# Routed experts of a fused two-layer block: rows that carry their token and expert number, outputs stored in token order block by block, and the expert register loaded one block ahead

## The chip, the cores and the metric

The kernel is one program on one core of a Trainium2 chip. The metric is device time in microseconds (us), from the start of the program to its end. A core has a matrix engine (TensorE, "PE" in the profile, with its weight loads as "PEld"), a vector engine (DVE), a scalar engine (ACT), GpSimd (POOL) and a sync engine (SP) that here only issues transfers. Each engine runs its own list of instructions in order; they wait for one another through counters called semaphores. Transfers (DMA) between HBM and the on-chip memory run beside the engines. In this kernel SP issues the direct ones; those whose rows are picked by a list of indices ("indirect") are issued by POOL.

## The reference, cut to what matters

The input is 16 sequences of 112 tokens with 256 numbers each (1792 tokens), with a context of 375 rows for each sequence. Four sub-layers follow one another, each behind a layer norm and added to x: a 16-head cross attention, a quantised feed-forward layer, a second cross attention (top 32 keys of each row, a state-space filter and a small feed-forward layer), and a layer of experts. The change touches only the last:

```
def _expert(x, Wg, Wu, Wd):
    return jax.nn.silu(x @ Wg.T) * (x @ Wu.T) @ Wd.T
shared = _expert(x, Wg_s, Wu_s, Wd_s)
logits = jnp.einsum('bsh,eh->bse', x, Wr) + rb
probs = jax.nn.sigmoid(logits)
scores, idx = jax.lax.top_k(probs, TOP_K)            # TOP_K = 2 of 8
cw = (jax.nn.one_hot(idx, E_ROUTED, dtype=x.dtype) * scores[..., None]).sum(-2)
out = shared
for e in range(E_ROUTED):
    out = out + cw[..., e:e + 1] * _expert(x, Wg[e], Wu[e], Wd[e])
```

Only two of the eight routed experts have a weight other than zero for a token, so 3584 (token, expert) pairs have to be computed. The inner size of an expert is 512.

## The kernel before

Sequences pass through the first three sub-layers in a software pipeline: orders written out by hand (one long list of calls for each engine) interleave the steps of several sequences. Step names begin with a, b, c, d, e or f for those sub-layers; the number in brackets is the sequence. The last sub-layer has steps that begin with `x_` (layer norm, router and shared expert, in four groups of four sequences) and, behind them, loops over blocks.

**The x stage.** `x_scale(g)` (ACT) writes the normed rows of group g into `ze`. PE turns them (`x_turn`), computes router logits and the shared expert (`x_gate`, `x_up`, `x_down`). DVE picks two experts per token (`x_choose`) and gives each pair a place in a table of rows in HBM, `routed_rows`: each expert has a region there, and the place is the rank of the token within the expert (`x_place`, which writes index lists `ixa` and `ixb`). ACT rounds the rows to 16 bits (`x_rows`), POOL computes the remainder (`x_rows_low`), and both halves lie side by side in `zrow`. `x_scatter(g)` (POOL) then writes the four sequences twice, as eight indirect transfers of 112 rows. The weights of nine experts (one shared, eight routed) come in 27 pieces of 512 KB; each is split by ACT and DVE (`x_weight(n)`) into two 16-bit halves. POOL also computes the low half of the shared expert's hidden values (`x_hidden_low`). `x_table` (DVE) turns the count of rows per expert into a table of 35 blocks of 128 rows: where a block's rows start (`iblk`), which expert's weights it takes (`wblk`), and where each token's two outputs will be found later (`ya`, `yb_`).

**The block loop.** 35 blocks always run. For block b POOL gathers 128 rows into one of three buffers `zb3`. PE turns them with four 16-bit transposes (`turn_rows`), ACT copies the result (`keep_rows`), PE does gate and up (`gate`, `up`, six products of 512 columns each), ACT the SiLU, DVE the product (`times`), PE four transposes of 32-bit data (`turn_hidden`), ACT and DVE split the result in two halves (`hidden_high`, `hidden_low`), PE does the last product in twelve pieces of 256 columns (`expert_out`), DVE copies it out (`keep_out`), and SP stores 128 rows of 1 KB into `routed_outputs`, in block order. PE's order in one turn of the loop is gate(b+1), turn_hidden(b), up(b+1), turn_rows(b+2), expert_out(b). `gate` begins with a `value_load`, which puts the block's weight address from `wblk` into a register of PE.

**The end.** When the last block is stored, POOL gathers the two outputs of every token, as 32 indirect transfers of 112 rows (16 sequences times two). DVE adds them to x with their weights in four groups of four sequences (eight instructions each), and SP stores each group to the output.

The lines that the rows below name in this kernel: L2390 `x_scatter`, L2573 the gather of block rows, L804 the store of block outputs, L2581 the gathers at the end, L807 the store of the result, L800 the expert weights, L1551 `turn_rows`, L1562 to L1564 `gate` and `up`, L1579 `turn_hidden`, L819 to L821 `expert_out` (and other products), L2205 SiLU, L1610 every copy of ACT, L2227 every elementwise step of POOL, L2591, L2594 and L2597 the helpers of DVE, L3768 `keep_out`.

## Time and profile before

| | us |
|---|---|
| median of 3 runs (1515.47 to 1519.85) | 1515.65 |
| the profiled execution | 1515.31 |
| its span in the profile | 1513.5 |
| PE busy | 1328.7 (88%) |
| DVE busy | 1103.2 (73%) |
| ACT busy | 809.5 (53%) |
| POOL busy | 561.4 (37%) |

All times of rows are microseconds from the start of the span. The profiled execution took 1.8 us more than its span. Busy shares are averages over stages with different limits: PE is idle for the last 50 us, in which POOL issues transfers, and nearly full while blocks run.

### The profile page before, as it was taken

To read this page: it belongs to the slowest core of one execution; us is meant where nothing else is said; L and a number is where in the kernel's file an instruction comes from. 1 tells how busy PE (TensorE), PEld (TensorE's weight loads), DVE (VectorE), ACT (ScalarE), POOL (GpSimd) and SP (SyncE) were. 2 spreads that over 40 slices of the span, in tenths; PEclk is the share of its full clock that TensorE was granted. 3 is DMA by queue.
4 is the path that set the end of the run, shared out by engine and by line. 5 is a ranking of instruction groups with operands and counts; after the bars stand their busy time and mean duration, and the time that the engine had idled before them with its cause. 6 is when DMAs were issued, how large, how long until landed. Compare 5 with 4: busy or idle time off the path is not lost. (4 is left out here: it accounts for less than half of the span.)

```text
span 1513.5 us, 29818 instructions
## 1 busy us (share of the span) xinstructions
PE 1328.7 (88%) x10342; PEld 978.4 (65%) x10342; DVE 1103.2 (73%) x2837; ACT 809.5 (53%) x1823; POOL 561.4 (37%) x727
## 2 busy tenths in 40 slices
PE   1798989999999999999999999999677585999950
PEld 1476757777777777777777777777445463555530
DVE  6535397898988989889898888988879764333323
ACT  3555465766757667576675765757347551333310
POOL 2737022333323433334333343332346755111125
PEclk9899789999999999999999999999769777999985
DMA  8600021101011010110101101000032421111114
GB/s 194 186 12 3 4 75 48 37 12 48 1 47 39 11 47 2 47 44 5 48 2 47 48 1 48 2 2 2 0 116 87 165 86 43 49 53 53 49 49 122
DMA packets 80769, 73.19 MB, mean 48 GB/s; under 512 B 15552, under 2 KB 70496, under 8 KB 80624
## 3 DMA queue, kind: packets, MB, share of 16 engines
q1 hardware_dynamic: 75360, 59.23, 13.8%
q0 software_dynamic: 4752, 11.93, 2.6%
q8 instruction: 88, 1.44, 0.4%
q14 instruction: 57, 0.47, 0.1%
q10 hardware_dynamic: 512, 0.11, 0.0%
HBM read 45.33 MB, written 25.94 MB: 47 GB/s over the span
## 5 line engine op out<-in xcount | busy, mean ns | idle before, releaser
L2227 POOL TENSOR_TENSOR arena<-arena 112x256 f32<-112x256 f32 (+7 forms) x528 | 408.0, 783 | 679.3 <-DVE arena L2591 460.7
L1610 ACT ACTIVATE arena<-psum 125x336 f32<-125x336 f32 (+13 forms) x852 | 392.7, 494 | 436.6 <-PE psum L839 149.4
L819 PE MATMUL psum<-arena 128*128 128x112 f16 (+8 forms) x1452 | 376.2, 281 | 38.7 <-POOL arena L2227 15.2
L820 PE MATMUL psum<-arena 128*128 128x112 f16 (+8 forms) x1452 | 372.6, 278 | 0.0
L821 PE MATMUL psum<-arena 128*128 128x112 f16 (+8 forms) x1452 | 370.8, 277 | 0.0
L2597 DVE SCALAR_TENSOR_TENSOR arena<-arena 112x256 f32<-112x256 f32 (+8 forms) x319 | 237.0, 756 | 62.7 <-DMA arena<-routed_outputs,arena 34.0
L819 PEld LDWEIGHTS psum<-arena 128*128 128x128 f16 (+2 forms) x1452 | 170.5, 117 | 116.9 <-issue 82.5
L2594 DVE TENSOR_TENSOR arena<-psum,arena 128x224 f16<-128x224 f32 (+7 forms) x255 | 141.4, 557 | 137.5 <-ACT arena L1610 114.6
L839 PE MATMUL psum<-arena 112*125 112x112 f32 (+2 forms) x1136 | 188.5, 281 | 38.8 <-DVE arena L2594 15.3
L921 PEld LDWEIGHTS psum<-arena 125*112 125x112 f32 x1536 | 176.9, 180 | 39.6 <-issue 26.9
L839 PEld LDWEIGHTS psum<-arena 112*125 112x125 f32 (+2 forms) x1136 | 154.5, 179 | 64.2 <-issue 18.1
L921 PE MATMUL psum<-arena 125*112 125x64 f32 x1536 | 189.2, 262 | 1.5 <-issue 1.5
L821 PEld LDWEIGHTS psum<-arena 128*128 128x128 f16 (+2 forms) x1452 | 168.7, 116 | 30.7 <-issue 2.8
L820 PEld LDWEIGHTS psum<-arena 128*128 128x128 f16 (+2 forms) x1452 | 169.1, 116 | 16.0 <-issue 1.6
L2597 DVE SCALAR_TENSOR_TENSOR arena<-psum,arena 112x256 f32<-112x256 f32 (+4 forms) x183 | 109.8, 601 | 74.5 <-PE psum L821 51.6
L1652 ACT ACTIVATE arena<-psum,arena 112x375 f32<-112x375 f32 x256 | 146.8, 576 | 28.7 <-DVE arena L2721 27.4
L2591 DVE TENSOR_SCALAR arena<-arena 112x1 f32<-112x1 f32 (+8 forms) x471 | 126.8, 273 | 7.2 <-POOL arena L2227 2.2
L2721 DVE TENSOR_REDUCE arena<-psum 112x2 f32<-112x750 f32 x128 | 117.7, 920 | 16.8 <-PE psum L898 15.4
L898 PE MATMUL psum<-arena 64*112 64x375 f32 x512 | 116.4, 532 | 0.1
L2835 DVE MAX8 arena<-arena 112x8 f32<-112x375 f32 x192 | 104.1, 542 | 5.9 <-DVE arena L2845 0.4
L2845 DVE MATCH_REPLACE8 arena<-arena 112x375 f32<-112x375 f32 x192 | 102.1, 532 | 0.3 <-issue 0.3
L830 PE MATMUL psum<-arena 128*128 128x375 f16 (+2 forms) x288 | 98.2, 341 | 0.0
(116 smaller groups left out, 1636.1 us busy)
## 6 DMA issues: line engine op xcount, KB each, us to landing
routed_rows<-arena SPq DMA_DIRECT2D x12, 1280.0 KB, 6.3
arena<-in_e_gate_dram SPq DMA_DIRECT2D x9, 512.0 KB, 4.7
arena<-in_e_up_dram SPq DMA_DIRECT2D x9, 512.0 KB, 4.9
arena<-in_e_down_dram SPq DMA_DIRECT2D x9, 512.0 KB, 5.7
arena<-in_ctx_dram SPq DMA_DIRECT2D x16, 281.2 KB
routed_outputs<-arena SPq DMA_DIRECT2D x35, 128.0 KB, 1.7
arena<-in_L_ffn_w_dram SPq DMA_DIRECT2D x4, 512.0 KB, 5.9
arena<-in_L_xattn_W_dram SPq DMA_DIRECT2D x4, 512.0 KB, 3.7
```

The costliest lines, as they stand in the source:

```text
L819: mm(o, lh[0], rh[0], start=first, stop=False)
L820: mm(o, lh[0], rh[1], start=False, stop=False)
L821: return mm(o, lh[1], rh[0], start=False, stop=last)
L839: i = nc.tensor.transpose(o[:, k * m:(k + 1) * m], x, identf[0:m, 0:m])
L921: n = mm(bank(BK_O, T, DH0, (h % 8) * DH0), PTs[:, h % 2, j * T:(j + 1) * T], V[:, j, h * DH0:(h + 1) * DH0], start=(j == 0), stop=(j == G ...
L1610: return nc.scalar.activation(o, i, ACT.Copy, scale=scale)
L1652: nc.scalar.activation(Pr[:, h % PRR, :], bank(BK_S + h % 2, T, G), ACT.Exp, bias=nmx[:, h:h + 1], accum_out=rsum[:, h:h + 1]).then_inc(a_ ...
L2227: return nc.gpsimd.tensor_tensor(o, a, b, op)
L2591: return V_.tensor_scalar(o, i, a, b, op0, op1) if op1 is not None else V_.tensor_scalar(o, i, a, None, op0)
L2594: return V_.tensor_tensor(o, a, b, op)
L2597: return V_.scalar_tensor_tensor(o, a, s, b, op0, op1, **kw)
L2721: V_.tensor_reduce(nmx[:, 2 * p:2 * p + 2], psum[0:T, BK_S:BK_S + 2, 0:G], AX_X, ALU.max, negate=True).then_inc(a_mx, 1)
```

## The change

Rows go to `routed_rows` as 264 numbers of 32 bits (1056 bytes) instead of 256 high and 256 low halves (1024 bytes). Number 256 is the token number counted from 1 and number 257 the higher of its two expert numbers. So `x_rows` (ACT) and `x_rows_low` (POOL) are gone, `ze` has two buffers, and `turn_rows` does two transposes of 32-bit data; their result is split by `keep_rows` (ACT, high half) and a new step `rows_low` (DVE). A new step `destination` (DVE) computes for the 128 rows of a block where each output goes: the token number, plus 1792 if the row's higher expert is above the expert of this block; row 0 takes those of unused places. POOL stores the block with one indirect transfer by that list. At the end SP loads both outputs of every token with eight direct transfers of 448 rows, and the 32 gathers and the part of `x_table` that served them are gone. PE loads the weight address of block b+2 behind gate(b+1).

```
-            for b in range(NBLK):
-                sp.wait_ge(r_y, r_y_0 + b + 1)
-                sp.dma_start(ys[b * BLK:(b + 1) * BLK, :], yst[b % 2]).then_inc(r_st[b % 2], 16)
+            for k in range(2):
+                sp.wait_ge(r_st[k], 16 * len(range(k, NBLK, 2)))
+            for g in range(NCH):
+                for k in range(2):
+                    first = 1 + k * REG + g * CH
+                    sp.dma_start(yg[k][:, g * CHB:(g + 1) * CHB, :],
+                                 ys[first:first + CH, :].rearrange("(q t) d -> t q d", t=T)).then_inc(f_ld[g], 16)
...
             def turn_rows(b):
                 pe.wait_ge(r_ld[b % 3], 16 * (b // 3 + 1))
-                pe.wait_ge(r_zc, r_zc_0 + b) if b else pe.wait_ge(x_h, x_h_0 + NG * 4)
-                o = psum[0:128, 3, :].bitcast(F16)
-                for k in range(4):
-                    i = nc.tensor.transpose(o[:, k * BLK:(k + 1) * BLK], zb3[b % 3][:, k * 128:(k + 1) * 128], identh)
+                pe.wait_ge(r_zl, r_zl_0 + b) if b else pe.wait_ge(x_h, x_h_0 + NG * 4)
+                for k in range(2):
+                    i = nc.tensor.transpose(bank(3, 128, BLK, k * BLK), zb3[b % 3][:, k * 128:(k + 1) * 128], identf)
...
+            def address(b):
+                at_block[b] = pe.value_load(wblk[0:1, b:b + 1], min_val=0, max_val=(NR - 1) * WE)
+
             def gate(b):
-                pe.wait_ge(r_zc, r_zc_0 + b + 1)
-                at_block[b] = pe.value_load(wblk[0:1, b:b + 1], min_val=0, max_val=(NR - 1) * WE)
+                pe.wait_ge(r_zl, r_zl_0 + b + 1)
...
             for b in range(NBLK):
                 if b + 1 < NBLK:
                     gate(b + 1)
+                if b + 2 < NBLK:
+                    address(b + 2)
                 turn_hidden(b)
...
-                copy(zbT[b % 2], psum[0:128, 3, :].bitcast(F16)[:, 0:512].rearrange("p (k t) -> p k t", k=4)
-                     ).then_inc(r_zc, 1)
+                copy(zbT[b % 2][:, 0:2, :], halves(bank(3, 128, D))).then_inc(r_zc, 1)
...
             def x_scatter(g):
-                pool.wait_ge(x_rl, x_rl_0 + g + 1)
-                pool.wait_ge(x_pos, x_pos_0 + g * 2 + 2)
+                pool.wait_ge(x_z, x_z_0 + STARTS[g + 1])
+                pool.wait_ge(x_pos, x_pos_0 + g * 4 + 4)
...
-            pool.wait_ge(x_yi, x_yi_0 + 2)
-            for k in range(2):
-                pool.wait_ge(r_st[k], r_st_0 + 16 * len(range(k, NBLK, 2)))
-            for q in range(NB):
-                for k, ix in enumerate((ya, yb_)):
-                    nc.gpsimd.indirect_dma_start(yg[k][:, q, :], None, ys,
-                                                 bass.IndirectOffsetOnAxis(ix[:, q:q + 1], 0)
-                                                 ).then_inc(f_ld[q // CHB], 16)
+            def gather(b):
+                if b >= 3:
+                    pool.wait_ge(r_zt, r_zt_0 + b - 2)
+                    pool.wait_ge(r_dx, r_dx_0 + 2 * (b - 2))
+                nc.gpsimd.indirect_dma_start(zb3[b % 3], None, zs,
...
+            def store(b):
+                pool.wait_ge(r_dx, r_dx_0 + 2 * (b + 1))
+                pool.wait_ge(r_y, r_y_0 + b + 1)
+                if b:
+                    pool.wait_ge(r_st[(b - 1) % 2], 16 * ((b + 1) // 2))
+                nc.gpsimd.indirect_dma_start(ys, bass.IndirectOffsetOnAxis(didx[b % 2], 0), yst[b % 2],
+                                             None).then_inc(r_st[b % 2], 16)
+
+            for b in range(3):
+                gather(b)
+            for b in range(NBLK):
+                if b + 3 < NBLK:
+                    gather(b + 3)
+                store(b)
...
+            def destination(b):
+                dve.wait_ge(r_ld[b % 3], 16 * (b // 3 + 1))
+                if b >= 2:
+                    dve.wait_ge(r_st[b % 2], 16 * (b // 2))
+                ts(dtmp[b % 2], zb3[b % 3][:, D + 1:D + 2], eblk[:, b:b + 1], float(REG), ALU.is_gt,
+                   ALU.mult).then_inc(r_dx, 1)
+                dve.wait_ge(r_dx, r_dx_0 + 2 * b + 1)
+                tt(didx[b % 2], dtmp[b % 2], zb3[b % 3][:, D:D + 1], ALU.add).then_inc(r_dx, 1)
+
+            def rows_low(b):
+                dve.wait_ge(r_zc, r_zc_0 + b + 1)
+                tt(zbT[b % 2][:, 2:4, :], halves(bank(3, 128, D)), zbT[b % 2][:, 0:2, :], ALU.subtract).then_inc(r_zl, 1)
...
             for b in range(NBLK):
                 hidden_low(b)
                 if b + 1 < NBLK:
                     times(b + 1)
+                if b + 2 < NBLK:
+                    rows_low(b + 2)
+                destination(b)
                 keep_out(b)
```

The hand-written orders are also rewritten from sequence 13 on. PE does the router of group 3 (`x_turn`, `x_logits`, `x_ranks`) ahead of `x_down` of group 2; DVE does x_place(3) and x_table before the last eight weight pieces and ends with x_weight(26), x_combine(3, 3); POOL does x_scatter(3) before the low halves of group 3.

**POOL, around the last scatters and into the block loop.** In the kernel before, the last scatter stands behind the low halves of group 3, a gather of the block loop has one wait (`a_outputs_transposed`: the rows of an earlier block are turned), and 32 gathers of outputs follow.

```order
527 L2390 DMA routed_rows<-arena 15360x512 [waits context_low_half_cleared,pool_constants_ready]
528 L2390 DMA routed_rows<-arena 15360x512 x7
529 L2227 TENSOR_TENSOR arena<-arena 112x4x256 [waits p_context_high_part]
530 L2227 TENSOR_TENSOR arena<-arena 128x448 [waits a_outputs_high_part] x4
531 L2390 DMA routed_rows<-arena 15360x512 [waits context_low_half_cleared,pool_constants_ready]
532 L2390 DMA routed_rows<-arena 15360x512 x7
...
534 L2573 DMA arena<-routed_rows,arena 128x512 x2
535 L2573 DMA arena<-routed_rows,arena 128x512 [waits a_outputs_transposed] x32
536 L2581 DMA arena<-routed_outputs,arena 112x256 [waits d_mask_loaded_1,d_mask_loaded_0,b_residual_updated]
537 L2581 DMA arena<-routed_outputs,arena 112x256 x31
```

The same place in the changed kernel, where `b_residual_updated` is the semaphore of `destination` and `d_split` that of `keep_out`:

```order
521 L2381 DMA routed_rows<-arena 15360x264 [waits context_low_half_cleared,a_transposed_kept]
522 L2381 DMA routed_rows<-arena 15360x264 x7
523 L2223 TENSOR_TENSOR arena<-arena 128x448 [waits a_outputs_high_part] x3
524 L2381 DMA routed_rows<-arena 15360x264 [waits context_low_half_cleared,a_transposed_kept]
525 L2381 DMA routed_rows<-arena 15360x264 x7
526 L2223 TENSOR_TENSOR arena<-arena 128x448 [waits a_outputs_high_part] x4
...
528 L2562 DMA arena<-routed_rows,arena 128x264 x2
529 L2562 DMA arena<-routed_rows,arena 128x264 [waits b_residual_updated,a_outputs_transposed]
530 L2571 DMA routed_outputs<-arena 3585x256 [waits d_split,b_residual_updated]
531 L2562 DMA arena<-routed_rows,arena 128x264 [waits b_residual_updated,a_outputs_transposed]
532 L2571 DMA routed_outputs<-arena 3585x256 [waits r_outputs_stored_0,d_split,b_residual_updated]
```

The step of the low half of the rows (row 529 before) is gone, the last scatter moved ahead of the low halves of group 3, each gather of the loop has a second wait (for `destination`), a store with two or three waits stands behind it, and the gathers of the end are gone.

**PE, from the gate product of a block to its second product, before:** the register load (TENSOR_LOAD and two register steps) stands directly ahead of the gate product.

```order
7058 L1569 TENSOR_LOAD arena [waits b_gelu_done]
7059 L1569 ISA x2
7060 L1562 ISA [waits b_first_transposed_kept]
7061 L1562 MATMUL psum<-arena 128x512
...
7069 L1564 MATMUL psum<-arena 128x512
7070 L1579 MATMUL psum<-arena 128x128 [waits d_normed,c_context_split]
7071 L1579 MATMUL psum<-arena 128x128 x3
7072 L1562 ISA [waits c_context_split]
```

The same place after:

```order
7060 L1564 ISA [waits b_first_transposed_kept,c_film_in_kept]
7061 L1564 MATMUL psum<-arena 128x512
...
7069 L1566 MATMUL psum<-arena 128x512
7070 L1570 TENSOR_LOAD arena
7071 L1570 ISA x2
7072 L1583 MATMUL psum<-arena 128x128 [waits d_normed,c_context_split]
7073 L1583 MATMUL psum<-arena 128x128 x3
7074 L1564 ISA [waits c_context_split]
```

The load moved behind the six gate products and ahead of `turn_hidden`, and has no wait of its own.

## Rows read from the trace of the kernel before

**Rows 1.** Time order, from the last block output to the end (start, us, engine).
```profile
1461.92 0.42 DVE L3768 COPY arena<-psum 128x256 f32<-128x256 f32 x1 [1.67 <-PE psum L821]
...
1464.82 0.96 POOL L2581 DMA_INDIRECT arena<-routed_outputs,arena  x1 [27.14 <-DMA routed_outputs<-arena]
...
1476.14 3.38 DVE L2597 SCALAR_TENSOR_TENSOR arena<-arena 112x256 f32<-112x256 f32 x8 [13.80 <-DMA arena<-routed_outputs,arena]
...
1506.45 3.38 DVE L2597 SCALAR_TENSOR_TENSOR arena<-arena 112x256 f32<-112x256 f32 x8 [6.71 <-DMA arena<-routed_outputs,arena]
```

**Rows 2.** Chain of waits: POOL after the last store landed.
```profile
1462.37 1.69 DMA routed_outputs<-arena
1464.09 0.73 issue
```

**Rows 3.** Transfers: issues, KB each, median us from issue to landing.
```profile
out_dram<-arena SPq DMA_DIRECT2D x4, 448.0 KB, 3.3
...
arena<-routed_rows,arena POOLq DMA_INDIRECT x35, 2.7
...
routed_rows<-arena POOLq DMA_INDIRECT x32, 3.2
```

**Rows 4.** Stretches: busy us by engine, then PEclk, DMA share, GB/s.
```profile
1217.00:1262.00 45.00, 38.14 (x265) 28.12 (x264) 33.11 (x104) 25.00 (x37) 27.80 (x23) 0.80 0.19 59
...
1284.05:1453.50 169.45, 162.55 (x1057) 99.75 (x1057) 56.82 (x99) 55.53 (x99) 28.36 (x30) 1.00 0.16 50
...
1465.00:1504.00 39.00, 0.00 (x0) 0.00 (x0) 10.03 (x24) 0.00 (x0) 29.55 (x32) 0.52 0.42 124
```

**Rows 5.** Time order, one turn of the block loop.
```profile
1354.01 0.39 PE L1551 MATMUL psum<-arena 128*128 128x128 f16 x4
1354.21 0.69 DVE L2597 SCALAR_TENSOR_TENSOR arena<-psum,arena 128x512 f32<-128x512 f32 x1
...
1354.44 0.60 ACT L1610 ACTIVATE arena<-psum 128x512 f16<-128x512 f16 x1 [0.87 <-PE psum L1551]
...
1354.67 0.94 POOL L2573 DMA_INDIRECT arena<-routed_rows,arena  x1 [4.36 <-PE psum L1551]
...
1355.55 0.27 PE L820 MATMUL psum<-arena 128*128 x1
...
1355.65 0.27 PE L821 MATMUL psum<-arena 128*128 x1
...
1356.14 0.39 PE L1562 MATMUL psum<-arena 128*128 x1 [0.21 <-issue]
...
1357.44 0.60 PE L1579 MATMUL psum<-arena 128*128 128x128 f32 x4
```

**Rows 6.** Instructions by shape: count, busy, mean ns, idle before.
```profile
L1610 ACT ACTIVATE arena<-psum 128x224 f16<-128x224 f32 x64 | 21.4, 356 | 42.9 <-PE psum L839 29.7 <-PE psum L1029 13.2
...
L2594 DVE TENSOR_TENSOR arena<-psum,arena 128x224 f16<-128x224 f32 x64 | 24.6, 384 | 13.4 <-ACT arena L1610 13.4
...
L2594 DVE TENSOR_TENSOR arena<-arena 128x1 f32<-128x1 f32 x8 | 1.3, 163 | 0.3
```

**Rows 7.** Time order, from the last place list to the first block.
```profile
1258.39 0.24 DVE L2591 TENSOR_SCALAR arena<-arena 112x4 int32<-112x4 f32 x2
...
1259.41 0.94 POOL L2390 DMA_INDIRECT routed_rows<-arena  x1 [2.02 <-DVE arena L2591]
...
1268.32 0.94 POOL L2390 DMA_INDIRECT routed_rows<-arena  x1 [0.30 <-issue]
...
1271.76 0.99 POOL L2573 DMA_INDIRECT arena<-routed_rows,arena  x1 [2.49 <-issue]
...
1274.71 0.59 PE L1551 MATMUL psum<-arena 128*128 128x128 f16 x4 [9.40 <-DMA arena<-routed_rows,arena]
```

**Rows 8.** Time order, POOL and DVE during a scatter beside weight pieces.
```profile
1197.87 3.48 DVE L2597 SCALAR_TENSOR_TENSOR arena<-arena 128x1024 f16<-128x1024 f32 x3
...
1198.46 3.71 POOL L2390 DMA_INDIRECT routed_rows<-arena  x1 [0.30 <-issue]
```

681 lines of the change are left out of this document (332 added, 349 removed), and 18 rows, old and new, of the table DRAIN.

## The prediction, written before the changed kernel was run

> **What bounds the kernel now.** I read the time order of the end first, since the engine table shows TensorE at 88% and the last slice shows it idle. The last block output is copied by 1462.34 and the span ends at 1513.5: 51.2 us in which PE does nothing [rows 1, 4]. The store lands 1.69 us after its issue, and 0.73 us later POOL starts the first of 32 gathers [rows 2], one every 1.24 us (0.94 and a gap of 0.30). The first group of eight additions on DVE starts at 1476.14, the last at 1506.45, 3.38 us long; both groups between wait for a transfer too, and the transfer engines are only 42% busy at 124 GB/s [rows 1, 4]. So the issue of gathers by POOL bounds the end, not the movement of bytes.
>
> Next the block loop. 33 turns take 169.45 us, 5.135 us each, with PE busy for 162.55 of them at full granted clock [rows 4]. In a turn the last product of `expert_out` starts at 1355.65; products of 256 columns follow one another every 0.10 to 0.11 (1355.55, 1355.65), so the next could start at 1355.76, and it starts at 1356.14: a gap of 0.38 us, where the register load stands [rows 5]. The gather of a turn waits for `turn_rows` of the same turn; three buffers let it run nearly two turns ahead of its use.
>
> Last the stage ahead of the loop. The place lists of group 3 end at 1258.63, eight scatters run from 1259.41 to 1269.26, the first gather starts at 1271.76 and PE's first transpose at 1274.71 after 9.40 us of idle time [rows 7].
>
> **The change, part by part.** The sum is made against the profiled execution, 1515.31 us with a span of 1513.5; the median of the three runs is 1515.65, 0.3 more, which I neglect.
>
> *The end.* The last store is now indirect, with more than one wait. What does a POOL transfer take to start after a wait? A gather of the loop has one wait; it starts at 1354.67, 0.27 after the transposes end (1354.01 + 0.39) [rows 5]. A scatter has two, and the one that holds it is the second; it starts 0.78 after DVE ended [rows 7], and the gathers at the end, with three waits, take 0.73 after the landing [rows 2]. I use 0.76 wherever a new POOL transfer is held by another wait than its first. Store 34 also waits for store 33 to land, and the last two blocks come closer together than a turn; I allow 0.4 for that. It starts at 1462.34 + 0.76 + 0.4 = 1463.5, lands 3.0 later (between the 2.7 of a gather and 3.2 of a scatter [rows 3]) at 1466.5. SP starts its eight loads there. A transfer of 448 KB of 1 KB rows takes 3.3 us alone [rows 3]. What each further one adds isn't shown. Rows bound it: 124 GB/s at a share of 0.42 is 295 GB/s at a full share [rows 4], 1.56 us for 458,752 bytes; and all of 3.3 if nothing overlapped. I take 1.75, near the first, since all eight are queued together: the first pair lands after 3.3 + 1.75 = 5.1, the last at 3.3 + 7 x 1.75 = 15.6. DVE's four groups take 3.4 each, the pairs come every 3.5, so the last group ends at 1466.6 + 15.6 + 3.4 = 1485.6. Behind it stand the same store and the same 3.7 us as now (1513.5 less 1509.83). End: 1489.3 instead of 1513.5, a gain of 24.2. With 1.56 it is DVE that sets the pace, gain 25; with 3.3 the last pair lands at 26.4, gain 13.
>
> The page "DMA: Bandwidth & Descriptors" of the Trainium skill (Anatomy of one DMA) gives a transfer about 2.0 us plus its bytes at 436 GB/s. For 448 KB that would be 3.05 us, where the trace has 3.3; by that page's rate the eight loads would take some 10.4 us, DVE would set the pace, and the gain would be 1 us larger, as an estimate.
>
> *The block loop, PE.* The register load goes behind gate(b+1). There the products in front of it take 0.217 us each instead of 0.11 (six from 1356.14 to 1357.44 [rows 5]), so more of its 0.38 can be covered; bounds are 0 and 0.38 saved. Two transposes of 32-bit data take the place of four of 16-bit data; four take 0.60 and 0.39 [rows 5], half of 0.60 is no more than 0.39, so I count nothing. PE alone could do a turn in 4.76 to 5.14; I take 4.85.
>
> *The block loop, the new ring.* But gather(b+3) now waits for destination(b), which DVE does behind rows_low(b+2), which needs `keep_rows` of turn_rows(b+2). And turn_rows(b+3), one turn later, needs that gather. From the start of turn_rows(b+2): ACT starts at 0.43 to 0.47 (1354.44 less 1354.01 [rows 5]); its copy of 256 columns takes 0.38 (0.356 for 224 [rows 6]), so 0.85. DVE is just done with `times` (1354.21 + 0.69 is 0.89 after that start [rows 5]); rows_low 0.42 (0.384 for 224 columns [rows 6]), 1.31; two instructions of one column, 0.16 each [rows 6], the second behind a wait, 1.6. POOL is held by its second wait, 0.76: 2.37. Landing 2.7 [rows 3]: 5.07. PE picks up 0.13 to 0.24 later (1274.71 is 0.24 after 1271.76 + 2.71): 5.2 to 5.3. The ring is longer than PE's own turn, so it sets the turn: 5.24, 0.105 more than now, times 33 is 3.5 us lost. The bounds: with 0.27 for POOL the ring is 4.75 and PE sets 4.85, a gain of 9; with a landing of 3.2, 5.74, a loss of 20. I take 2.7, since a gather of the same 128 rows is in the rows, 32 bytes shorter. POOL itself has room: a gather and a store are 2 x 1.24 of 5.24. Store(b) waits for keep_out(b), starts near 3.6 and lands near 6.8 in that count, ahead of store(b+1) at 8.8. Nothing but the next gather is behind it.
>
> *The stage ahead.* Gone are four ACT copies and four POOL steps of rows, and 1.65 us of DVE in x_table behind the block table; added are three small DVE instructions per group. The last scatter moves ahead of four low halves of POOL, and x_place(3) ahead of weight pieces of 1.16 us each [rows 8]. What is late next? From 1217 to 1262 PE is busy 38.1 of 45, DVE 33.1, POOL 27.8 [rows 4]. DVE's 33.1 and some 5 behind 1262, three weight pieces more (3.5), 1.65 less and 1 for the new steps are 41: from 1217 to 1258, and x_weight(26), which every gather waits for, ends near 1263 if DVE's waits for PE stay at some 5 us. POOL does its four low halves only after scatter 3, so x_down(3, .) ends near 1268. Both put PE's first transpose near 1268.2 instead of 1274.7: a gain of 6.5. Bounds: nothing gained or 2 lost (scatters beside DVE's weight pieces get long, below), and 12 (all the idle 9.4 us, and PE then starts the loop without the half clock of its first turn).
>
> A scatter beside three weight pieces took 3.71 us instead of 0.94 [rows 8]. The Trainium skill, "GPSIMD Engine Reference" (Specs table, SBUF interfaces), says that POOL shares its memory interfaces with VectorE and contends with VectorE instructions that have two on-chip inputs, as a weight piece has. Scatter 3 ran alone in the trace and would now run beside such pieces; by that rule it would take some 3 us longer, which is why I don't take more than 6.5. In the loop itself DVE's long instructions read one input from the accumulation memory, and the 35 gathers stay at 0.94.
>
> **Sum.** 1515.3 - 24.2 - 6.5 + 3.5 = 1488.1. I say 1488.
>
> **The rivals.**
> *PE sets the turn, not the ring.* For it: PE is 96% busy in the loop now, and 0.76 rests on places other than this loop. Against it: the order of POOL shows the second wait at every gather. Then the loop gains 9 instead of losing 3.5: 1475.5.
> *The end is bound by the loads, or the stage ahead gives nothing.* For it: no row shows eight such loads in a queue, and the hand-written order has its own waits. Loads at 2.5 us each give 3.3 + 17.5 = 20.8 for the last pair, a gain of 19; with nothing from the stage ahead, 1515.3 - 19 + 3.5 = 1500.
> *Slower than before.* One mechanism: the ring grows. 35 stores now write some 900 unused places to row 0, all on one address, and if that holds the transfer engines or store(b) until gather(b+4), every turn waits. It decides when the turn passes 5.135 + 27/33 = 5.95 us, a gather that lands 3.4 us after its start instead of 2.7. At 6.1 us: 1515.3 - 30.7 + 32 = 1516.5, and above. Against it: the transfer engines are 16% busy in the loop [rows 4], and no gather there was late.
>
> **How the numbers follow.** Forecast 55%; PE sets the turn 14%; loads or stage 25%; slower 6%. The likeliest case alone spans 1482 to 1495 (1.56 or 2.2 us per load, the ring 5.15 to 5.35, the stage 4 to 9). The range 1475 to 1503 takes in the third case and reaches the second. A measurement of this kernel can tell 0.3% (4.5 us) from no change. Faster by more than that is all of the first three cases and a little of their tail: 0.94; within it 0.02; slower 0.04.
>
> **What would show it.** The turn: gate products 5.2 to 5.3 apart, PE's idle time ahead of `turn_rows` put down to the transfer of rows; if it is 4.85 with no such idle time, the ring is wrong. The gather should start 0.7 to 0.8 after destination(b). The register load: no gap ahead of the gate product. The end: eight loads, DVE's first group some 9 to 10 us after the last keep_out, the span's end 27 us after it. The stage: first transpose near 1268. It would be wrong as a whole if stores hold POOL or the gathers land later than 3.4 us.

## The result, and the profile after

The changed kernel takes 1505.09 us (median of 5, 1501.47 to 1506.27), the kernel before 1515.65 (median of 5 beside it). The ratio is 0.9919, 95% interval 0.9901 to 0.9938: 10.6 us faster. The prediction was 1488, range 1475 to 1503: the sign was right, the time 2 us outside the range, the gain less than half of the 27 us expected. The profiled execution took 1505.09 with a span of 1503.1, against 1513.5 before.

The difference of the two spans, -10.4 us, split at four marks that both traces have (first PE transpose of the block loop, first and last `keep_out`, end), and at one instruction of ACT near 1010 us, the 1600th in time order (its waits counted too), up to which both programs do nearly the same:

| stretch | before | after | difference | forecast |
|---|---|---|---|---|
| start to ACT's 1600th instruction | 1008.3 | 1012.0 | +3.7 | 0 |
| to the first transpose of the loop | 266.4 | 271.6 | +5.2 | -6.5 |
| to the first `keep_out` | 14.3 | 12.75 | -1.6 | 0 |
| to the last `keep_out` (34 steps) | 172.9 | 178.8 | +5.9 | +3.5 |
| to the end | 51.6 | 27.95 | -23.6 | -24.2 |

So the end came as forecast; the miss of 17 us is 3.7 in the start, 11.7 in the stage ahead of the loop, 2.4 in the loop and 0.6 in the end, less 1.6 in the loop's first blocks.

The end, in time order (start, us, engine; L3777 is `keep_out`, L2571 the store, L806 the loads, L810 the store of the result). It answers to [rows 1]:

```profile
1475.15 0.42 DVE L3777 COPY arena<-psum 128x256 f32<-128x256 f32 x1 [1.36 <-PE psum L824]
1477.07 0.97 POOL L2571 DMA_INDIRECT routed_outputs<-arena  x1 [3.21 <-DMA routed_outputs<-arena]
1480.21 6.69 SPq L806 DMA_DIRECT2D arena<-routed_outputs  x8
1485.96 13.47 DVE L2593 SCALAR_TENSOR_TENSOR arena<-arena 112x256 f32<-112x256 f32 x32 [10.38 <-DMA arena<-routed_outputs]
```

The 32 gathers are gone. SP issues its loads 4.6 us after the last `keep_out`, DVE starts 5.75 later and goes through its 32 instructions without a gap; 3.7 us behind it the span ends. The transfers, which answer to [rows 3]:

```profile
issues: line engine op xcount, KB each, median us to landing
arena<-routed_outputs SPq DMA_DIRECT2D x8, 448.0 KB, 8.3
out_dram<-arena SPq DMA_DIRECT2D x4, 448.0 KB, 4.4
...
arena<-routed_rows,arena POOLq DMA_INDIRECT x32, 2.8
```

One turn of the loop, only the instructions of the ring (L1553 `turn_rows`, L1618 `keep_rows`, L2590 `rows_low` and last part of `destination`, L2562 the gather). It answers to [rows 5]:

```profile
1353.14 0.44 PE L1553 MATMUL psum<-arena 128*128 128x128 f32 x2 [0.37 <-DMA arena<-routed_rows,arena]
...
1353.62 0.38 ACT L1618 ACTIVATE arena<-psum 128x256 f16<-128x256 f32 x1 [1.45 <-PE psum L1553]
...
1354.03 0.42 DVE L2590 TENSOR_TENSOR arena<-psum,arena 128x256 f16<-128x256 f32 x1 [0.53 <-ACT arena L1618]
...
1354.38 0.20 DVE L2587 TENSOR_SCALAR arena<-arena 128x1 f32<-128x1 f32 x1
...
1354.61 0.16 DVE L2590 TENSOR_TENSOR arena<-arena 128x1 int32<-128x1 f32 x1
...
1355.53 0.97 POOL L2562 DMA_INDIRECT arena<-routed_rows,arena  x1 [2.91 <-DVE arena L3777]
...
1358.44 0.44 PE L1553 MATMUL psum<-arena 128*128 128x128 f32 x2 [0.52 <-DMA arena<-routed_rows,arena]
```

From transpose to transpose it is 5.30 us, and the transpose waits for the gather. The table of waits from 1290 to 1450 us (us in total, times, longest) says that nearly every turn does:

```profile
PE psum L1553 <- DMA arena<-routed_rows,arena: 15.2, 29, 1.9
```

The releaser that the POOL row names, `keep_out`, isn't what holds it: it ends at 1355.35, the destination at 1354.77, and the distance from the destination is 0.75 or 0.76 in each of the 32 turns that have this gather. One experiment below settles it.

The stage ahead of the loop (L2381 scatters, L2593 on DVE weight pieces of 128x1024 and products of 128x448, L799 the last weights' load). It answers to [rows 7]:

```profile
1254.58 1.59 POOL L2381 DMA_INDIRECT routed_rows<-arena  x1 [1.88 <-DVE arena L2587]
1256.47 1.97 POOL L2381 DMA_INDIRECT routed_rows<-arena  x1 [0.30 <-issue]
...
1265.09 0.94 POOL L2381 DMA_INDIRECT routed_rows<-arena  x1 [0.30 <-issue]
...
1280.72 1.00 POOL L2562 DMA_INDIRECT arena<-routed_rows,arena  x1 [8.54 <-DVE arena L2593]
```
```profile
1249.86 0.63 DVE L2593 SCALAR_TENSOR_TENSOR arena<-psum,arena 128x448 f32<-128x448 f32 x1 [4.79 <-POOL arena L2223]
...
1267.22 0.95 DVE L2593 SCALAR_TENSOR_TENSOR arena<-psum,arena 128x448 f32<-128x448 f32 x2 [5.13 <-POOL arena L2223]
```
```profile
1269.34 0.37 SPq L799 DMA_DIRECT2D arena<-in_e_down_dram  x1
```

Group 3's scatters start 4.8 us earlier than before, although the start was 3.7 late. But DVE then stands idle for 5.13 us: `x_times(3, 2)` needs the buffer that POOL's `x_hidden_low(3, 0)` frees, and that subtraction now stands behind the eight scatters. Group 2 has the same some 17 us earlier: `x_times(2, 3)` waits 4.79 us for `x_hidden_low(2, 1)`, which stands behind that group's eight scatters. No run below takes this wait away alone. Weight pieces 20 to 26 come after the wait of 5.13 us, SP's last weight load is issued only at 1269.34, and the gathers, which wait for all weight pieces, start at 1280.72 instead of 1271.76.

### The profile page after: what moved, and what is told of

Its sections match the earlier page's. It is cut to its first block, busy times and chain, and to the rows that moved or that the text cites. A ratio compares the mean times of both kernels' runs of the same rounds, so it can differ in the third digit from the quotient of the medians.

```text
span 1503.1 us, 29888 instructions
## 1 busy us (share of the span) xinstructions
PE 1326.5 (88%) x10272; PEld 978.1 (65%) x10272; DVE 1121.5 (75%) x2947; ACT 799.6 (53%) x1819; POOL 559.4 (37%) x726
## 4 chain that ended last, share of the span: by engine, by line
PE 70%; DMA 8%; DVE 7%; POOL 5%; issue 5%; ACT 3%; SPq 3%; POOLq 0%; DVEq 0%; ACTq 0%
PE psum L924 10%; PE psum L822 9%; PE psum L824 8%; PE psum L823 8%; PE psum L842 8%; PE psum L901 7%; DMA arena<-routed_rows,arena 6%; PE psum L833 3%; PE psum L834 3%; POOL routed_rows L2381 3%; PE psum L1017 2%; DVE arena L2593 2%; POOL arena L2223 2%; SPq L769 2%; ACT arena L1618 2%
## 5 line engine op out<-in xcount | busy, mean ns | idle before, releaser
L2223 POOL TENSOR_TENSOR arena<-arena 112x256 f32<-112x256 f32 (+7 forms) x524 | 402.1, 777 | 693.0 <-DVE arena L2587 466.8
L1618 ACT ACTIVATE arena<-psum 125x336 f32<-125x336 f32 (+13 forms) x852 | 385.5, 485 | 465.6 <-PE psum L842 161.4
L2590 DVE TENSOR_TENSOR arena<-psum,arena 112x512 f32<-112x512 f32 (+8 forms) x290 | 156.8, 541 | 160.5 <-ACT arena L1618 135.5
L2593 DVE SCALAR_TENSOR_TENSOR arena<-arena 112x256 f32<-112x256 f32 (+7 forms) x319 | 234.9, 749 | 39.0 <-ACT arena L1618 17.0
L842 PEld LDWEIGHTS psum<-arena 112*125 112x125 f32 (+2 forms) x1136 | 156.5, 182 | 73.1 <-issue 17.5
L2593 DVE SCALAR_TENSOR_TENSOR arena<-psum,arena 112x256 f32<-112x256 f32 (+4 forms) x183 | 109.8, 602 | 73.2 <-PE psum L824 50.1
L1660 ACT ACTIVATE arena<-psum,arena 112x375 f32<-112x375 f32 x256 | 146.7, 575 | 27.7 <-DVE arena L2717 26.5
L2587 DVE TENSOR_SCALAR arena<-arena 112x1 f32<-112x1 f32 (+10 forms) x510 | 131.1, 262 | 8.1 <-POOL arena L2223 2.7
## 6 DMA issues: line engine op xcount, KB each, us to landing
routed_rows<-arena SPq DMA_DIRECT2D x12, 1320.0 KB, 10.6
```

Of the source, the lines that this page charges most:

```text
L842: i = nc.tensor.transpose(o[:, k * m:(k + 1) * m], x, identf[0:m, 0:m])
L1618: return nc.scalar.activation(o, i, ACT.Copy, scale=scale)
L1660: nc.scalar.activation(Pr[:, h % PRR, :], bank(BK_S + h % 2, T, G), ACT.Exp, bias=nmx[:, h:h + 1], accum_out=rsum[:, h:h + 1]).then_inc(a_ ...
L2223: return nc.gpsimd.tensor_tensor(o, a, b, op)
L2590: return V_.tensor_tensor(o, a, b, op)
L2593: return V_.scalar_tensor_tensor(o, a, s, b, op0, op1, **kw)
```

## The experiments

The numbers of all runs first. "Start" is the time of ACT's 1600th instruction, "gather" the first gather less the start, "turn" the mean of 33 steps from `keep_out` to `keep_out` (the last, shorter one left out), "end" the time from the end of the last `keep_out` to the span's end. All of them are of the profiled execution; the time is the median. Three profiled executions lie well off their median: 1503.27 with the register load in gate, 1479.88 with the early destination and old orders, 1492.56 with the weight pieces ahead.

| kernel | time | start | gather | turn | end |
|---|---|---|---|---|---|
| before | 1515.65 | 1008.3 | 263.4 | 5.135 | 51.1 |
| after | 1505.09 | 1012.0 | 268.7 | 5.31 | 27.5 |
| after, again | 1502.43 | 1009.6 | 268.3 | 5.26 | 28.4 |
| after, gather waits for destination first | 1489.12 | 1009.0 | 268.2 | 4.82 | 27.8 |
| after, early destination | 1483.69 | 1008.6 | 268.7 | 4.78 | 27.3 |
| the same, again | 1483.84 | 1007.4 | 268.7 | 4.78 | 27.9 |
| early destination, register load in gate | 1496.76 | 1012.9 | 268.8 | 5.16 | 28.6 |
| before, register load ahead | 1502.21 | 1010.0 | 263.0 | 4.78 | 51.0 |
| after, old orders | 1500.34 | 1006.3 | 267.3 | 5.31 | 28.4 |
| the same, again | 1500.04 | 1006.0 | 267.4 | 5.28 | 28.3 |
| early destination, old orders | 1484.93 | 1007.1 | 264.0 | 4.78 | 28.6 |
| early destination, weight pieces ahead | 1490.76 | 1012.4 | 271.6 | 4.78 | 28.5 |
| early destination, scatters in halves | 1484.07 | 1007.7 | 269.1 | 4.78 | 28.2 |
| early destination, subtractions out | 1484.21 | 1010.8 | 266.8 | 4.78 | 28.2 |
| early destination, half the additions | 1484.35 | 1012.0 | 268.8 | 4.78 | 26.5 |
| scatters in halves, end in five pieces | 1486.51 | 1010.3 | 268.4 | 4.78 | 28.5 |

**The ring of the block loop.** The destination is computed two blocks earlier, when the rows have landed, in four buffers:

```diff
             rows_low(0)
+            destination(0)
             times(0)
             rows_low(1)
+            destination(1)
...
                 if b + 2 < NBLK:
                     rows_low(b + 2)
-                destination(b)
+                    destination(b + 2)
```

> The changed kernel, with the store's destination computed when a block's rows are turned, two blocks ahead of where it stands now, in four buffers instead of two; the gather's wait on it is kept but is then always met. Theory A (the ring turn_rows, keep_rows, rows_low, destination, start of the gather 0.76 us, landing 2.7 to 2.9 us sets the turn at 5.31 us): without the destination and its late place in the ring, the matrix products set the turn; it falls to 4.85 to 4.95 us, 33 turns give 12 to 15 us, the time is 1490 to 1493, and TensorE's waits for rows (15.2 us in 29 waits between 1290 and 1450 us) are gone. Rival B (the products and the register load, or another transfer, already set the turn, the ring only looks close): the turn stays above 5.2 us and the time at 1502 to 1505.

Measured: 1483.69 (ratio to before 0.9784, 0.977 to 0.9798), 21.4 us under the changed kernel. 150 us of the loop, PE first (busy us and count by engine, then PEclk, DMA share, GB/s):

```profile
1293.40:1443.40 150.00, 148.85 (x941) 94.00 (x940) 73.77 (x187) 46.40 (x95) 61.68 (x63) 1.00 0.18 56
```

PE is busy 148.85 of 150 us, no wait of PE in the loop is left, and every turn but two is 4.78 us. Theory A holds, and gave more than the 12 to 15 us it expected, since its 4.85 to 4.95 for PE's own turn was too long: the ring set the turn. Of the 21.4 us the loop gave 17.5 (34 steps of 5.26 against 4.74 on average); 3.4 more are the earlier start of that execution.

In the next kernel only the order of the gather's two waits is turned round:

```diff
+                    pool.wait_ge(r_dx, r_dx_0 + 2 * (b - 2))
                     pool.wait_ge(r_zt, r_zt_0 + b - 2)
-                    pool.wait_ge(r_dx, r_dx_0 + 2 * (b - 2))
```

> The changed kernel, with one thing moved: the gather of the block loop waits first for the destination and then for the rows' turning (in the changed kernel the other way round). Nothing else differs. Theory A (how long the gather takes to start after the wait that blocks it depends on which of its two waits that is): it starts near 0.27 us instead of 0.76 us after the destination, the ring is 0.49 us shorter, the turn falls from 5.31 to 4.85 to 4.95 us and the time to 1491 to 1494. Rival B (0.76 us is what a start after VectorE's signal costs, whatever the order): the turn stays 5.3 us and the time 1505.

Measured: 1489.12 (1483.84 to 1492.14). DVE's end of the destination and the gather of one turn:

```profile
1354.52 0.16 DVE L2590 TENSOR_TENSOR arena<-arena 128x1 int32<-128x1 f32 x1
1354.95 0.97 POOL L2562 DMA_INDIRECT arena<-routed_rows,arena  x1 [2.48 <-DVE arena L2590]
```

The gather starts 0.27 us after the destination, in each of the 32 turns looked at, against 0.75 or 0.76 in all 32 of the changed kernel. Nothing but the order of two waits differs, so the releaser is the destination, and the price of a start depends on which wait blocks. The ring is then hardly shorter than PE's own turn: two turns with a late gather took 5.44 and 5.37 us, which the early destination doesn't show, and the runs spread over 8 us.

The late gathers have a companion in the traces. In the changed kernel 23 of these 32 gathers had no transfer of the DMA queue that the profile calls "instruction" (16 KB each, about one in 16 us) beside them, and each landed within 2.87 us; of the nine that had one, four took 3.24 to 4.27. In the repeat it is the same, with 3.08 to 3.73. No run moved these transfers, so that they are the cause isn't shown.

**The register load.** The early destination, with the load at the head of the gate product again:

```diff
             def gate(b):
                 pe.wait_ge(r_zl, r_zl_0 + b + 1)
+                address(b)
```

> The early destination, with the expert register loaded at the head of the gate product again, as before the change, instead of two blocks ahead. Theory A (the load at its old place costs what the turn lost, 5.135 us before the change against 4.78 us with the early destination): the turn is 5.1 to 5.15 us and the time 1495 to 1496. Rival B (the load was hidden behind the queued products; the shorter turn comes from elsewhere): the turn stays 4.78 us and the time 1484.

Measured: 1496.76 (1495.94 to 1503.27), 13.1 above. The last product of `expert_out` and the first of the gate:

```profile
1360.32 0.27 PE L824 MATMUL psum<-arena 128*128 x1
1360.88 0.39 PE L1564 MATMUL psum<-arena 128*128 x1 [0.29 <-issue]
```

0.56 us from start to start where 0.11 would do, and the mean turn is 5.16 against 4.78: theory A holds. And the same part of the change alone, in the kernel before:

```diff
                     gate(b + 1)
+                if b + 2 < NBLK:
+                    address(b + 2)
                 turn_hidden(b)
```

> The kernel before, with one part of the change alone: the expert register is loaded two blocks ahead, as the changed kernel does, instead of at the head of the gate product. Rows, stores and orders stay as they were before. Theory A (the load at the head of the gate product costs 0.35 us a turn, as the early-destination kernel with the load back in its old place showed: 5.14 against 4.78 us; and the kernel before has no ring through a destination): the turn falls from 5.135 to 4.78 to 4.80 us, 33 turns give 11 to 12 us, and the time is 1504 to 1505. Rival B (in the kernel before something else, the rows' turning or the gather, follows at once): the turn stays at 5.0 to 5.14 us and the time at 1511 to 1516.

Measured: 1502.21 (ratio 0.9908, 0.9893 to 0.9923), 13.5 us faster. The whole change gave 10.6 us, and 13.9 in the repeat (1502.43 with 1516.3 for the kernel before beside it). Theory A holds here too, and 2 us more than its 1504 to 1505. The first and the last block output:

```profile
1287.36 0.42 DVE L3774 COPY arena<-psum 128x256 f32<-128x256 f32 x1 [1.06 <-PE psum L821]
```
```profile
1448.50 0.42 DVE L3774 COPY arena<-psum 128x256 f32<-128x256 f32 x1 [1.68 <-PE psum L821]
```

161.1 us for 34 steps, where the kernel before took 172.9 (its last `keep_out` is at 1461.92 [rows 1]): the last step takes 3.4, the 33 others 4.78. The load hides completely behind gate(b+1). So the change had 12 us to win in the loop, and its ring took them back and 6 more.

**The stage ahead of the loop.** First all orders back to what they were. On POOL, for one, the subtractions stand ahead of the last scatters again:

```diff
-            x_scatter(2)
             x_hidden_low(2, 1)
...
-            x_scatter(3)
+            x_scatter(2)
             x_hidden_low(3, 0)
             x_hidden_low(3, 1)
             x_hidden_low(3, 2)
             x_hidden_low(3, 3)
+            x_scatter(3)
```

> The changed kernel, with the hand-written orders of sequences 13 to 15 and of the routed stage as they stood before, without the two steps for the rows (x_rows) that left with the change. Theory A (the late first turn of the block loop comes from the new orders: 5.1 us of VectorE idle behind the eight scatters of group 3 on GpSimd, then seven weight pieces of 1.22 us): the first gather, at 1280.72 us in the changed kernel's trace, comes 8 to 9 us earlier, near 1272, and the time falls from 1505.1 to 1495 to 1497. Rival B (the orders cost nothing, the stage is late because of what the scatters carry or because sequence 0 to 12 was late by 3.7 us already): the first gather stays within 2 us of 1280.7 and the time within 2 us of 1505. By both, the block loop keeps its 5.3 us a turn and the end its 27.5 us.

> Both together: the early destination in four buffers and the orders as they stood before. Theory A (orders and ring are two separate losses that add): 1505.1 less 8 to 10 for the orders less 12 to 15 for the ring: 1480 to 1485, with the first gather near 1272 us and a turn of 4.85 to 4.95 us. Rival B (one hides the other, since both only wait for the same transfers): no better than the better of the two alone, 1490 or more.

> The changed kernel with the orders as they stood before, again, beside the changed kernel on the same chip. Its first run took 1500.34 us, but on another call than the changed kernel. Theory A (the new orders cost some 5 us in the stage ahead of the block loop): 4 to 6 us under the changed kernel of this call. Rival B (counted from the 1600th ScalarE instruction, where the start has settled, both spans were 491.1 us: the orders cost nothing): within 2 us of it.

Measured: 1500.34 and 1500.04 with the changed kernel at 1505.09 and 1502.43, and 1484.93 against 1483.69 with the early destination. The first gather came 7.1 us earlier in the first run, and 5.7 of that are the earlier start: counted from the start it is 0.8 to 1.4 us, not 8 to 9, and the spans less their starts are 491.1 and 490.1 against 491.1 and 489.7. The first run's 4.8 us in the time fit neither theory; the 2.4 of the pair on one chip are nearer to rival B. With the early destination the gather came 4.8 us earlier, and 0.6 of that was given back in the first blocks and 0.7 to 1.3 at the end. The time is 1.2 us longer in the median, as rival B has it for orders on top of the ring; it lies in theory A's 1480 to 1485 only because the ring alone gave more than theory A took for it. But the profiled execution, the fastest of the five by 4.5 us, is 2.8 to 3.4 us shorter behind its start than the two of the early destination (470.5 against 473.3 and 473.9). So the medians show no cost of the new orders, the one trace some 3 us, and this isn't settled.

The orders trade one wait for another. With the old ones the weight pieces are done 247.8 us after the start and the first gather follows the last scatter, at 264.8; with the new ones the scatters are over at 254.0 and it follows the last weight piece, at 267.9. Even with the old orders the gather of the changed kernel is 3.9 us later than before (267.3 against 263.4), so the new orders aren't the whole of the 5.2 us. Why the old orders gave 264.0 in one kernel and 267.4 in the other, whose programs agree up to there but for the places of small buffers, stays open; the two traces part between 1142 and 1182 us, long before the last scatters.

Then three ways to take DVE's 5.13 us away, all on the early destination. Weight pieces into the gap:

```diff
             x_combine(2, 1)
+            x_weight(20)
+            x_weight(21)
+            x_weight(22)
+            x_weight(23)
             x_times(3, 2)
```

> The early destination, and on VectorE the last stage's weight pieces 20 to 23 ahead of the product x_times(3,2), which waits 5.1 us for GpSimd's scatters. Theory A (that wait pushes the seven weight pieces, and with them the first gather): the first gather comes 4 to 5 us earlier than in the early-destination kernel (1277.36 us, with the start's shift taken out), and the time is 1479 to 1480. Rival B (the last weight pieces wait for their transfers or for ScalarE, and the idle time only moves behind them): the first gather within 1 us of there and the time 1483 to 1485.

Measured: 1490.76, 7 us slower. The span of the profiled execution is 8.2 us longer, 3.8 of it from the start, 2.9 from the later gather and 1.2 from the end, so that some 4 us are the edit's. Both theories missed, since the gap got used and the stage still got longer. DVE's four pieces and its next wait, and one row of POOL:

```profile
1262.57 4.62 DVE L2593 SCALAR_TENSOR_TENSOR arena<-arena 128x1024 f16<-128x1024 f32 x4
1271.69 1.94 DVE L2593 SCALAR_TENSOR_TENSOR arena<-psum,arena 128x448 f32<-128x448 f32 x4 [4.50 <-POOL arena L2223]
```
```profile
1263.15 4.85 POOL L2381 DMA_INDIRECT routed_rows<-arena  x1 [0.30 <-issue]
```

The scatter that started beside DVE's train took 4.85 us instead of 0.94. The subtractions behind the scatters were 4.0 us later for it, and DVE waited 4.50 us again. The Trainium skill says of this, in "GPSIMD Engine Reference" (Specifications, SBUF interfaces), that POOL shares its interfaces to the on-chip memory with DVE and contends with DVE instructions that have two inputs there; the trace agrees, and the size is 3.9 us for four pieces in a row.

Scatters in two halves, with the first two subtractions between them:

```diff
-            x_scatter(3)
+            x_scatter(3, 0)
             x_hidden_low(3, 0)
             x_hidden_low(3, 1)
+            x_scatter(3, 1)
```

> The early destination, and on GpSimd the eight scatters of group 3 in two halves, with the two subtractions x_hidden_low(3,0) and (3,1) between them instead of behind them. Theory A (x_times(3,2) on VectorE waits 5.1 us for these subtractions only because the scatters stand before them; VectorE's train of seven weight pieces then starts and ends earlier): the wait falls under 1 us, the first gather comes 4 to 5 us earlier (its time less that of the 1600th ScalarE instruction: 264 us against 268.8), and the time is 1479 to 1480. Rival B (the scatters then run beside VectorE's weight pieces, and one of them takes several us, as the 4.85 us one in the kernel with the pieces moved ahead; or the last weights' transfers decide): the first gather is no more than 2 us earlier and the time is 1482 or more.

Measured: 1484.07, no gain. The wait of 5.13 us is gone, and another stands one step further, for PE's `x_down(3, 0)`:

```profile
1263.32 2.34 DVE L2594 SCALAR_TENSOR_TENSOR arena<-arena 128x1024 f16<-128x1024 f32 x2
1271.43 0.42 DVE L2594 SCALAR_TENSOR_TENSOR arena<-psum,arena 112x256 f32<-112x256 f32 x1 [5.77 <-PE psum L824]
```
```profile
1264.18 2.30 POOL L2381 DMA_INDIRECT routed_rows<-arena  x1 [0.30 <-issue]
1266.50 2.02 POOL L2223 TENSOR_TENSOR arena<-arena 128x448 f16<-128x448 f32 x2
```

`x_down` needs all four subtractions, and the last two (the 2.02 us from 1266.50) stand behind the second half, two of whose scatters were drawn out to 1.76 and 2.30 us by DVE's pieces. At last all four out from behind the scatters:

```diff
-            x_scatter(3)
+            x_scatter(3, 0, 2)
             x_hidden_low(3, 0)
             x_hidden_low(3, 1)
+            x_scatter(3, 2, 3)
             x_hidden_low(3, 2)
             x_hidden_low(3, 3)
+            x_scatter(3, 3, 4)
```

> The early destination, and on GpSimd all four subtractions x_hidden_low(3, 0) to (3, 3) taken out from behind the eight scatters of group 3: (3,0) and (3,1) after the fourth scatter, (3,2) and (3,3) after the sixth, the last two scatters behind them. Theory A (with the scatters in two halves x_down(3, 0) on TensorE still began only at 1268.6 us, when (3,3) ended at 1268.5 behind the last four scatters, and VectorE waited 5.8 us for its product; so the subtractions' place behind the scatters, all of them, is what pushed the first gather back): x_down(3, 0) begins 3 to 4 us earlier, the first gather falls from 268.8 to 264 to 265.5 us after the 1600th ScalarE instruction. In the time, 2 to 4 us under the early-destination kernel of this call. Rival B (the last weight piece's transfer, or scatters drawn out beside VectorE's pieces, follow at once): the first gather at 267.5 us or later after that instruction, and the time within 1.5 us of the other.

> The early-destination kernel again, to be compared on one chip with the kernel whose subtractions stand ahead of the scatters. Theory A (the turn and the stages are the same in every execution, and only the start differs): the turn 4.78 us, the first gather 268.8 us after the 1600th ScalarE instruction, the end 27.3 us after the last keep_out within 0.5 us, the time 1481 to 1486. Rival B (the stage ahead of the loop varies by microseconds too): the first gather more than 1 us away from 268.8.

Measured: 1484.21 against 1483.84; the first gather 266.8 us after the start against 268.7. That is 2 of the 3 to 5 us of theory A, and none of it is seen in the time. Between the two profiled executions the start is 3.4 us later and what follows it 1.2 us shorter. In the repeat the stage ahead and the turn were those of the first profile (268.7 and 4.78), as its theory A has it, and the end 0.6 us longer. What kept the rest:

```profile
1264.28 3.50 DVE L2595 SCALAR_TENSOR_TENSOR arena<-arena 128x1024 f16<-128x1024 f32 x1
```
```profile
1264.66 2.02 POOL L2223 TENSOR_TENSOR arena<-arena 128x448 f16<-128x448 f32 x2
```

One weight piece took 3.50 us instead of 1.22 beside POOL's two subtractions: here POOL held DVE. PE was idle for 6.17 us before `x_down(3, 0)`, and what came last was `x_combine(2, 3)`, which stands right behind that piece. It began 257.4 us after the start, 3.5 earlier than with the scatters in halves and 2.9 earlier than with none of this. So the place of the subtractions is the cause of the wait of 5.13 us, but taking it away brings only 2 us: in all three tries work of DVE or POOL beside the other's was drawn out, and another wait followed. The rest of the delay isn't settled.

**The start.** The changed kernel once more:

> The changed kernel itself, timed and profiled once more. Its first profile was 3.7 us late already at 122 us of the span and stayed so until 1036 us; the profiles of four variants whose code is the same up to there reach the same instruction between 5.7 us and 3.0 us earlier. Theory A (chance of the execution): this profile reaches it anywhere between 1006 and 1012 us, and the time is 1500 to 1506. Rival B (the change itself makes the start late): it reaches it at 1011 to 1013 us again, and the time is 1505.

Measured: 1502.43, and the start at 1009.6. Over all profiles the start lies between 1006.0 and 1012.9, for the same kernel at 1012.0 and 1009.6, or 1008.6 and 1007.4, and it goes with the clock that TensorE was granted between 40 and 122 us. The rows of that stretch for the latest start (the register load back in gate), the changed kernel and the old orders' repeat, in this order:

```profile
40.00:122.00 82.00, 69.18 (x644) 53.40 (x644) 36.03 (x61) 37.81 (x95) 39.75 (x73) 0.82 0.29 81
```
```profile
40.00:122.00 82.00, 69.48 (x652) 54.06 (x653) 35.59 (x60) 38.10 (x97) 40.53 (x74) 0.81 0.29 82
```
```profile
40.00:122.00 82.00, 69.55 (x695) 52.76 (x694) 38.50 (x65) 42.38 (x108) 43.47 (x78) 0.92 0.28 81
```

At 0.81 or 0.82 (four profiles) the start is 1012.0 to 1012.9, at 0.84 it is 1009.6, at 0.88 (seven) 1007.1 to 1010.8, at 0.90 to 0.92 (four) 1006.0 to 1008.3; from 122 to 1000 us all have 0.98 or 0.99. The clock isn't all of it, since at 0.88 alone the starts differ by 3.7 us. Theory A holds: the same kernel has early and late starts, so it isn't the change. In one comparison of medians some of it stays in.

**The end.** This kernel leaves out the additions of the second output, and SP's stores of the result wait for those of the first instead:

> The early destination, with the sixteen additions of the second routed output at the end left out (both loads stay), so that VectorE has 16 products of 0.42 us there instead of 32. Theory A (VectorE alone sets the end once the first loads have landed, 13.5 us without a gap): the end falls by 6 to 7 us, from 27.3 us after the last keep_out to 21, and the time to 1477. Rival B (the eight loads of 448 KB move 280 GB/s, 3.3 us for a group's two, as long as VectorE's 3.4 us for its eight products): the loads take over as the bound, the end falls by 2 to 4 us only, and the time is 1480 to 1482.

```diff
                 dve.wait_ge(f_ld[g], f_ld_0[g] + 32)
                 for q in range(g * CHB, (g + 1) * CHB):
                     stt(X[:, q, :], yg[0][:, q, :], ca[:, q:q + 1], X[:, q, :], ALU.mult, ALU.add).then_inc(f_a, 1)
-                dve.wait_ge(f_a, f_a_0 + (g + 1) * CHB)
-                for q in range(g * CHB, (g + 1) * CHB):
-                    stt(X[:, q, :], yg[1][:, q, :], cb_[:, q:q + 1], X[:, q, :], ALU.mult, ALU.add).then_inc(f_b, 1)
```

Measured: 1484.35; the end 26.5 us instead of 27.3 and 27.9. DVE's four groups there:

```profile
1467.84 1.67 DVE L2593 SCALAR_TENSOR_TENSOR arena<-arena 112x256 f32<-112x256 f32 x4 [9.98 <-DMA arena<-routed_outputs]
...
1472.09 1.67 DVE L2593 SCALAR_TENSOR_TENSOR arena<-arena 112x256 f32<-112x256 f32 x4 [2.57 <-DMA arena<-routed_outputs]
1475.88 1.67 DVE L2593 SCALAR_TENSOR_TENSOR arena<-arena 112x256 f32<-112x256 f32 x4 [2.12 <-DMA arena<-routed_outputs]
1479.09 1.67 DVE L2593 SCALAR_TENSOR_TENSOR arena<-arena 112x256 f32<-112x256 f32 x4 [1.53 <-DMA arena<-routed_outputs]
```

Half of DVE's work is gone, and the pairs of loads come every 3.2 to 4.3 us, about DVE's 3.4. The loads take over as the bound, as rival B has it, but the end falls by 0.8 to 1.4 us and not by 2 to 4, and the time doesn't fall: loads and additions are balanced. DVE's 13.47 us without a gap in the profile after looks like the bound and is only as long as the transfers beside it. Last, the end in five pieces of 2, 4, 4, 4 and 2 sequences:

```diff
+FIN = (0, 2, 6, 10, 14, 16)
...
-                sp.wait_ge(f_b, f_b_0 + (g + 1) * CHB)
+                sp.wait_ge(f_b, f_b_0 + FIN[g + 1])
```

> The kernel with the early destination and the scatters in two halves, and its end in five pieces of 2, 4, 4, 4 and 2 sequences instead of four pieces of 4. Theory A (the first product waits for 896 KB; with 448 KB it starts 1.6 us earlier, and the last store of 224 KB lands up to 1 us sooner): 1.5 to 2.5 us under the kernel without this. Rival B (smaller transfers cost as much as they bring, or the loads cannot keep up with VectorE): within 1 us of it.

Measured: 1486.51 against 1484.07, and the end 28.5 against 28.2. That is 2.4 us longer, neither theory's; the start of the profiled execution is 2.6 us later, and what follows it is as long (474.1 against 474.3). DVE does start earlier (3.9 us after SP's first load instead of 5.2) and then waits for the loads:

```profile
1464.11 1.80 DVE L2596 SCALAR_TENSOR_TENSOR arena<-arena 112x256 f32<-112x256 f32 x4 [8.24 <-DMA arena<-routed_outputs]
1469.05 3.38 DVE L2596 SCALAR_TENSOR_TENSOR arena<-arena 112x256 f32<-112x256 f32 x8 [3.14 <-DMA arena<-routed_outputs]
```

The version that beats both kernels is the changed one with the early destination: 1483.69 and 1483.84, 32 us or 2.2% under the kernel before. None of the additions to it brought more in the median.

## Why the prediction was right and wrong

*The end: right to 0.6 us.* Forecast 27.0 us from the last `keep_out`'s end to the span's end, measured 27.5; the loads' queue and the last 3.7 us as priced. The store started 1.5 us after `keep_out`, not 1.16: store 33's landing held it, and the allowance of 0.4 was 0.3 short. The text left open whether loads or DVE set the pace; it is both. In the trace of the changed kernel the four pairs landed 5.7, 9.2, 12.5 and 15.6 us after the first issue, where the forecast had 5.1 for the first and 15.6 for the last. The page "DMA: Bandwidth & Descriptors" of the Trainium skill (Anatomy of one DMA) gave 10.4 us for the eight loads as an estimate; it states its rate for transfers that GpSimd issues, and SP issued these. In the kernel with half the additions the last pair is used 16.9 us after the first issue, with stores of the result among them: the measurements decide, and they are slower than that page's rate.

*The ring: right in kind and step by step.* From the transposes' start the forecast had ACT at 0.43 to 0.47, `rows_low` at 0.89, the destination done at 1.6, the gather at 2.37 and the next transposes at 5.2 to 5.3; the rows above have 0.48, 0.89, 1.63, 2.39 and 5.30. The mis-sized term is the landing: 2.7 in the sum, 2.80 in the median and 2.91 in the mean, since four gathers took 3.24 to 4.27. Their turns took 5.67 to 6.70, and a ring without slack pays for each. PE picked a gather up sooner than the sum had it (0.04 instead of 0.13 to 0.24), so the mean turn is 5.31 instead of 5.24. In the repeat they cost less (5.26). Three of these turns are the same ones in both executions, the 13th, 25th and 31st, each with a transfer of the instruction queue beside its gather. The prediction said that no gather of the kernel before was late; two took 3.26 and 3.41, and nothing waited for them.

*PE's turn: too long by 0.07.* 4.85 was taken between 4.76 and 5.14, and 4.78 measured. The register load is hidden whole, 0.35 to 0.38 us a turn, and not only in the part that 4.85 meant. The rival "PE sets the turn", with 1475.5, was wrong for this change; its turn is what the kernel with the early destination then had.

*The loop's first blocks: left out.* They took 1.6 us less. The register load alone made them 2.7 us shorter in the kernel before, which is more than enough for it.

*The stage ahead: the step that failed.* Forecast 6.5 us gained, measured 5.2 lost. The forecast added up DVE's busy time from 1217, 41 us, with "some 5 us" of waits as before, and put x_weight(26) near 1263; it was done at 1279.9. From 1220.7, the same place with the late start, DVE was busy for 39.5 us, close to the sum, and idle for 19.7 instead of 5. Of these 11.6 are waits for POOL, where the kernel before had 1.3 up to its x_weight(26). The prediction named the four low halves behind the scatters and priced them for PE's `x_down` alone. It didn't ask who else waits for them: `x_times(3, 2)` on DVE, with seven weight pieces and SP's last weight load behind it, nor who waits behind group 2's scatters (`x_times(2, 3)`, 4.79 us). The prediction cited the contention of scatters with DVE and priced it at 3 us of a gain still left over; it was 1.7 us here, but wherever DVE's wait was filled it took the filling back. The bounds, 12 gained to 2 lost, didn't hold the 5.2 us lost. How much of them each wait is worth stays open: without the 5.13 us the first gather came only 1.9 us earlier, and with the old orders 0.8 to 1.4 or 4.8.

*The start: chance.* The sum had nothing for it. 3.7 us of the profile lie there; they go with a granted clock of 0.81 instead of 0.90 between 40 and 122 us, and the repeat was 2.4 us earlier.

*The rivals.* "Loads or stage ahead", at 1500, was the nearest, by half of its reasons: the loads were as forecast, the stage gave nothing and lost 5.2. The rival "slower" needed turns of 5.95 us; only three of 33 were longer.

## What to carry to other kernels

When a part of a change adds a wait to a transfer that feeds a loop, write the ring down with each step's time and compare it to the bound engine's turn; here 0.5 us too much cost 17 us, and computing a list of 128 numbers two blocks earlier gave it back. When a step is moved behind a long row of work on its queue, list all who wait for it, and what stands behind each of them; a busy-time sum doesn't see it. And run the parts of a change alone: the register load, the smallest of three, was worth as much as all three together.

## What the runs showed of the hardware

A GpSimd transfer started 0.27 us after the signal it waited for when that was its first wait, and 0.75 or 0.76 us when it was its second; turning two lines round changed nothing else, and the time by 13 to 16 us. A register load of TensorE at the head of the gate product cost 0.35 to 0.38 us a turn, and nothing behind the gate products, a block ahead. VectorE and GpSimd held each other in both directions: a scatter of 4.85 us instead of 0.94, a weight piece of 3.50 us instead of 1.22. An indirect gather with no instruction transfer beside it landed within 2.87 us in both profiles of the changed kernel, and every one that took more than 3 us had one beside it (3.08 to 4.27). What differs up to 122 us shifts the whole span, by 2.4 us between two executions of the changed kernel and by 6.9 over all profiles, and it goes with the clock granted there.
